# Expert numbers read at the top of a step, and the last batch's dispatch in another order

### Which function is being tuned?

```python
x = x + xattn(ctx_512, layernorm(x), Wq, Wk, gamma_raw)
h = layernorm(x).reshape(-1, H)                       # 2048 tokens
scores = sigmoid(h @ router_w)                        # 32 experts in 8 groups
# best 4 groups by their top two of (scores + bias), then the best 8 experts
top_k_index = top_k(masked, 8)
tkw = 2.5 * scores[top_k_index] / sum
routed = sum over the 8 of tkw * (silu(h @ w_gate[e]) * (h @ w_up[e])) @ w_down[e]
shared = silu(h @ sw_gate) * (h @ sw_up) @ sw_down
x = x + routed + shared
```

### What does the change do?

- Expert loop: PE, ACT and DVE read the step's expert numbers from `tile_info` at the top of a step; before, each was read just ahead of its use (on ACT and DVE the number for the conversion inside the branch).
- First block: the addition of the previous batch's fourth down block moves into the last batch's routing; the ranks, column counts, keys and the turning of the previous batch's `found` move to the second block; SP no longer waits at its end for the stores of the shares and the zeros (GpSimd waits for them later, as before).
- Second block: PE makes ranks and counts first; DVE finds keys first and goes through products, marks and lists in another order; the high part of the first expert's weights is converted earlier and that of the second later; the four down blocks write to four banks, the first ahead of the row listing, the fourth after the turning of the first two tiles' rows.
- `tab` and `onehot`, the operands of the row listing's matmuls, are f16.

```diff
-        tab = early("tab", [P, B, 2, P])
+        tab = early("tab", [P, B, 2, P], F16)
-        DB = (7, 5, 6, 7)
+        DB = ((7, 5, 6, 7),) * (B - 1) + ((6, 7, 5, 1),)
...
 first block, SP
-                sp.wait_ge(S["shares_stored"], 16 * B)
-                sp.wait_ge(S["zeroed"], 16)
...
 first block, PE, last batch
                         sum_marks(pe, p)
-                        s_gate_up(pe, b, 1, (0,))
-                        rank_tokens(pe, b)
-                        count_columns()
-                        s_gate_up(pe, b, 1, (1,))
-                        turn_found(pe, p)
+                        s_gate_up(pe, b, 1)
...
 first block, DVE, in routing
                         search_step(b + 1, 2)
+                    else:
+                        s_add(dve, b - 1, RT - 1)
...
-                    if p >= 0:
+                    if p >= 0 and more:
                         s_add(dve, p, 3)
...
                         s_product(dve, b, 0)
-                        find_keys(dve, ch, b)
...
-        onehot = sb("onehot", [P, 2 * B, NT])
+        onehot = sb("onehot", [P, 2 * B, NT], F16)
...
 second block, ACT
                 s_silu(act, b, 1)
+                s_high(act, b, 0)
                 copy_table(act, b - 1)
-                s_high(act, b, 0)
                 s_high(act, b, 1)
                 s_silu(act, b, 2)
+                convert_high(act, SH)
+                s_silu(act, b, 3)
                 s_high(act, b, 2)
+                s_high(act, b, 3)
                 copy_found(act, b)
-                s_silu(act, b, 3)
-                s_high(act, b, 3)
                 copy_table(act, b)
-                for e in range(AHEAD):
-                    convert_high(act, SH + e)
...
-                def next_weights(t):
-                    with act.If(info_of(act, 1, t) > 0):
-                        convert_high(act, info_of(act, 0, t) + (SH + AHEAD))
+                def next_weights(fresh, e):
+                    with act.If(fresh > 0):
+                        convert_high(act, e + (SH + AHEAD))
...
                 split_rows(0, 0)
                 split_rows(1, 1)
+                for e in range(1, AHEAD):
+                    convert_high(act, SH + e)
                 gates(0, 0)
...
                     s = i % 2
+                    fresh, e = info_of(act, 1, t), info_of(act, 0, t)
                     split_rows(t + 2, s)
-                    next_weights(t)
+                    next_weights(fresh, e)
...
 second block, DVE
+                find_keys(dve, ch, b)
+                s_product(dve, b, 1)
                 count_tiles()
                 mark(dve, b, 0)
                 mark(dve, b, 1)
-                s_product(dve, b, 1)
+                s_product(dve, b, 2)
+                find_slots()
                 mark(dve, b, 2)
+                s_product(dve, b, 3)
                 mark(dve, b, 3)
-                s_product(dve, b, 2)
                 round_uses()
-                find_slots()
                 list_tiles()
-                s_product(dve, b, 3)
+                s_add(dve, b, 0)
                 list_rows()
                 convert_low(dve, SH)
-                for i in range(RT):
+                for i in range(1, RT - 1):
                     s_add(dve, b, i)
-                for e in range(1, AHEAD):
-                    convert_low(dve, SH + e)
...
                 split_rows(1, 1)
-                gates(0, 0, 0)
+                s_add(dve, b, RT - 1)
+                for e in range(1, AHEAD):
+                    convert_low(dve, SH + e)
+                gates(0, 0, 0, info_of(dve, 0, 0))
...
                     s = x % 2
+                    fresh, e, next_e = info_of(dve, 1, t), info_of(dve, 0, t), info_of(dve, 0, t + 1)
                     split_rows(t + 2, s)
-                    next_weights(t)
-                    gates(t + 1, 1 - s, (x + 1) % XG)
+                    next_weights(fresh, e)
+                    gates(t + 1, 1 - s, (x + 1) % XG, next_e)
...
 second block, PE
                 b = B - 1
+                rank_tokens(pe, b)
+                count_columns()
+                turn_found(pe, b - 1)
                 s_gate_up(pe, b, 2)
-                s_gate_up(pe, b, 3, (0,))
+                s_gate_up(pe, b, 3)
                 sum_starts()
+                list_tiles()
                 sum_marks(pe, b)
-                s_gate_up(pe, b, 3, (1,))
-                list_tiles()
                 turn_found(pe, b)
+                s_down(pe, b, 0)
                 list_rows()
-                for i in range(RT):
+                for i in range(1, RT - 1):
                     s_down(pe, b, i)
                 pe.wait_ge(S["tables_ready"], 1)
-                pe.wait_ge(S["added"], TT)
...
+                pe.wait_ge(S["added"], TT - 3)
                 rows_T(0, 0, 0)
+                pe.wait_ge(S["added"], TT - 2)
                 rows_T(1, 1, 1)
-                gate_up_of(0, 0)
+                s_down(pe, b, RT - 1)
+                gate_up_of(0, 0, info_of(pe, 0, 0))
+                pe.wait_ge(S["added"], TT)
...
                     s = i % 2
+                    e, before_e = info_of(pe, 0, t + 1), info_of(pe, 0, t - 1)
                     rows_T(t + 2, s, (i + 4) % XG)
-                    gate_up_of(t + 1, 1 - s)
+                    gate_up_of(t + 1, 1 - s, e)
                     hidden_T(t, s)
-                    down_of(t - 1, 1 - s)
+                    down_of(t - 1, 1 - s, before_e)
```

More of the change, by code:

```diff
@@ L284, in s_down @@
             pe.wait_ge(S["s_lo"], SC * (b + 1))
-            if i == RT - 1:
+            if i == RT - 1 and b < B - 1:
                 pe.wait_ge(S["added"], RT * b + 1)
             pe.wait_ge(S["s_hid"], SC * (b + 1))
-            three(bank[DB[i]][:, :], lambda a, c: s_hT16[:, a, c, i * P:(i + 1) * P],
+            three(bank[DB[b][i]][:, :], lambda a, c: s_hT16[:, a, c, i * P:(i + 1) * P],
                   lambda w, c: dn16[:, c // IC, w, c % IC, :], SC).then_inc(S["s_down"], 1)
@@ L318, in s_add @@
             a = acc[:, RT * b + i, :]
-            nc.vector.scalar_tensor_tensor(a, bank[DB[i]][:, :], 1.0 / W_SCALE, a, ALU.mult, ALU.add).then_inc(S["added"], 1)
+            nc.vector.scalar_tensor_tensor(a, bank[DB[b][i]][:, :], 1.0 / W_SCALE, a, ALU.mult, ALU.add).then_inc(S["added"], 1)
         def rank_tokens(pe, b):
@@ L642, in logits @@
                     t.then_inc(S["logits_ready"], 1)
[L644 to L651, removed]
                 context_T(0)
@@ L1394, in split_rows, with gates @@
                                     ALU.subtract).then_inc(S["rows_low"], 1)
-                def gates(t, s, x):
-                    share = xg[:, x, bass.ds(info_of(dve, 0, t) + H, 1)]
+                def gates(t, s, x, e):
+                    share = xg[:, x, bass.ds(e + H, 1)]
                     dve.wait_ge(S["tile_silu"], t + 1)
@@ L1402, in gates, with next_weights @@
                                            ALU.mult, ALU.mult).then_inc(S["tile_hid"], 1)
-                def next_weights(t):
-                    with dve.If(info_of(dve, 1, t) > 0):
-                        convert_low(dve, info_of(dve, 0, t) + (SH + AHEAD))
+                def next_weights(fresh, e):
+                    with dve.If(fresh > 0):
+                        convert_low(dve, e + (SH + AHEAD))
                 def hidden(t, s):
@@ L1437, in _, with count_columns @@
             def _(pe):
+                def count_columns():
+                    pe.wait_ge(S["found_ready"], B - 1)
+                    for b in range(B):
+                        nc.tensor.matmul(bank[INFO][:, b:b + 1], earlier[:, b * RT:(b + 1) * RT, :].rearrange("p g e -> p (g e)"),
+                                         ones[:, 0:1], start=True, stop=True)
+                    nc.tensor.matmul(bank[INFO][0:E, B:B + 1], earlier[:, TT, :], ones[:, 0:1],
+                                     start=True, stop=True).then_inc(S["columns_ready"], 1)
                 def sum_starts():
@@ L1488, in rows_T, with gate_up_of @@
                     last.then_inc(S["rowsT_ready"], 1)
-                def gate_up_of(t, s):
-                    e = info_of(pe, 0, t)
+                def gate_up_of(t, s, e):
                     pe.wait_ge(S["weights_low"], e * (16 * PIECES) + (SH + 1) * (16 * PIECES))
@@ L1506, in hidden_T, with down_of @@
                     transposes(s).then_inc(S["tile_hidT"], 1)
-                def down_of(t, s):
-                    w_slot = (info_of(pe, 0, t) + SH) % WS
+                def down_of(t, s, e):
+                    w_slot = (e + SH) % WS
                     pe.wait_ge(S["tile_hlo"], t + 1)
@@ L1515, in down_of @@
                           lambda w, c: dn16[:, bass.ds(w_slot, 1), w, c, :].rearrange("p a n -> p (a n)"), IC).then_inc(S["tile_down"], 1)
+                pe.wait_ge(S["added"], TT - 3)
                 rows_T(0, 0, 0)
+                pe.wait_ge(S["added"], TT - 2)
                 rows_T(1, 1, 1)
```

(14 more changed lines are left out.)

### What does the profiler show before the change?

One profiled execution on the slowest core, in us unless ns is written; L12 is line 12 of the kernel. 1 busy time (PEld: TensorE's weight loads), 2 busy tenths in 40 slices (PEclk: granted clock), 3 DMA queues, 4 the chain that ended last, 5 costly groups with the idle time before them and its releaser, 6 DMA issues.

```text
span 1050.9 us, 21209 instructions
## 1 busy us (share of the span) xinstructions
PE 915.5 (87%) x4604; PEld 493.5 (47%) x4605; DVE 577.8 (55%) x1321; ACT 490.8 (47%) x994; POOL 430.3 (41%) x348
## 2 busy tenths in 40 slices
PE   4259688888777999999999999999999999999994
PEld 1144354535343555555545544545545554545542
DVE  5958798889775334446453454444454445454331
ACT  5376472743032443446454454444455454463331
POOL 2011001110023555554665554545555564655653
PEclk8569888797888999999999999999999999999998
DMA  5211020111227687778888778778778788877654
GB/s 160 89 41 52 16 84 35 41 43 41 71 94 264 139 186 177 165 174 211 185 187 177 172 174 202 143 204 183 167 201 190 219 183 219 183 168 135 126 105 74
DMA packets 90271, 149.27 MB, mean 142 GB/s; under 512 B 9649, under 2 KB 46769, under 8 KB 90225
## 3 DMA queue, kind: packets, MB, share of 16 engines
q0 software_dynamic: 33120, 80.64, 39.3%
q1 hardware_dynamic: 57104, 68.13, 19.6%
HBM read 101.55 MB, written 47.20 MB: 142 GB/s over the span
## 4 chain that ended last, share of the span: by engine, by line
PE 54%; issue 6%; DVE 4%; ACT 3%; DVEq 2%; ACTq 2%; DMA 0%; POOL 0%; SPq 0%; POOLq 0%
PE bank L258 46%; PE bank L1487 5%; PE bank L1478 3%; ACT gu L240 2%; DVEq L1170 2%; ACTq L1170 1%; DVE gu L247 1%; DVE hid L1401 1%; PE bank L1459 0%; DVE mark_p L400 0%; ACT xgT L1257 0%; DVE mark_q L407 0%; DMA stage_dn<-in_L_ffn_w_down_dram 0%; DVEq L247 0%; ACTq L240 0%
## 5 line engine op out<-in xcount | busy, mean ns | idle before, releaser
L258 PE MATMUL bank<-gu,xgT 128*128 x1764 | 407.6, 381 | 10.3 <-issue 7.0
L1213 POOL DMA_INDIRECT out_dram<-y,ids_i x145 | 235.5, 1624 | 276.0 <-DMA out_dram<-y,ids_i 143.1
L258 PEld LDWEIGHTS bank<-gu,xgT 128*128 128x128 f16 x1764 | 172.7, 98 | 190.6 <-issue 18.2
L258 PE MATMUL bank<-dn,hT 128*128 x870 | 211.7, 379 | 15.3 <-issue 15.3
L1393 DVE TENSOR_TENSOR xgT<-bank,xgT 128x512 f16<-128x512 f32 x148 | 101.8, 688 | 166.2 <-ACT xgT L1257 166.2
L1201 POOL DMA_INDIRECT xg<-xrows,ids_i x153 | 158.7, 1037 | 64.0 <-issue 39.3
L1401 DVE SCALAR_TENSOR_TENSOR hid<-bank,xg,silu 128x256 f32<-128x256 f32 x147 | 70.8, 482 | 169.8 <-ACT silu L1263 163.9
L1263 ACT ACTIVATE silu<-bank 128x256 f32<-128x256 f32 x147 | 55.7, 379 | 206.7 <-PE bank L258 204.9
L1282 ACT ACTIVATE y<-bank 128x512 f32<-128x512 f32 x145 | 86.9, 599 | 125.4 <-PE bank L258 125.4
L258 PEld LDWEIGHTS bank<-dn,hT 128*128 128x128 f16 x870 | 84.8, 98 | 89.7 <-issue 22.2
L247 DVE SCALAR_TENSOR_TENSOR gu<-stage_gu,gu (+1 forms) x64 | 75.5, 1221 | 56.0 <-ACT gu L240 56.0
(11 more groups left out here) (217 smaller groups left out, 770.6 us busy)
## 6 DMA issues: line engine op xcount, KB each, us to landing
stage_gu<-in_L_ffn_w_gate_dram SPq DMA_DIRECT2D x32, 512.0 KB
stage_gu<-in_L_ffn_w_up_dram SPq DMA_DIRECT2D x32, 512.0 KB
stage_dn<-in_L_ffn_w_down_dram SPq DMA_DIRECT2D x32, 512.0 KB
x_sb<-in_x_dram SPq DMA_DIRECT2D x4, 1024.0 KB, 6.6
xrows<-adj SPq DMA_DIRECT2D x4, 1024.0 KB, 4.2
out_dram<-acc SPq DMA_DIRECT2D x4, 1024.0 KB, 4.7
xg<-xrows,ids_i POOLq DMA_INDIRECT x153, 4.4
out_dram<-y,ids_i POOLq DMA_INDIRECT x145, 5.1
```

Of the source, the lines that this page charges most:

```text
L258: last = nc.tensor.matmul(out_ap, stationary(a, c), moving(w, c), start=(c == 0 and (a, w) == parts[0]), stop=(c == chunks - 1 and (a, w) ...
L1213: g_.indirect_dma_start(out, bass.IndirectOffsetOnAxis(ap=ids_i[:, t:t + 1], axis=0), y[:, t % YS, :], None, compute_op=ALU.add).then_inc( ...
```

### What were the times without the change?

| | |
|---|---|
| time, median of 3 (us) | 1054.2 (1052.93 to 1055.31) |
| profiled execution, its time (us) | 1052.7 |
| its span (us) | 1050.9 |
| PE busy | 915.5 us, 87% |
| DVE busy | 577.8 us, 55% |
| ACT busy | 490.8 us, 47% |
| POOL busy | 430.3 us, 41% |
| mean granted TensorE clock | 0.935 |

### What was predicted before the run?

It took the kernel as bound by TensorE, hardly stopping in the expert loop, and by a serial chain between routing and loop. 1054 less 13 for the loop and 10 for the chain gave 1031 us, range 1018 to 1044.

### Faster or slower?

New time over old: 0.9892, so faster.

The changed kernel took 1043.79 us (median of four runs, 1041.34 to 1044.36), the kernel before 1054.76 us (median of four, 1052.93 to 1055.89): a ratio of 0.9892, 95% interval 0.9873 to 0.9911. That is 11 us less; 23 were forecast, and the time lies just inside the upper end of the stated range, 1044.

A forecast was written before the change was run, and what follows sets the result against it.

The forecast's parts named there:

- 13 us forecast for the loop: Expert loop: 10 us off the idle time ahead of the two products and 3 off the wait for hid.
- 10 of the 22.3 us of idle time: Expert loop, TensorE: reading expert numbers at a step's top takes 10 us off unexplained idle time ahead of both products.
- keeping 12 of the 22.3 us: Expert loop: only 10 of the 22.3 us go, since after each backward jump the reads stay bare.
- 3 us from the wait for hid: Loop, ahead of hid's transposes: 3 of 6.5 us go, as the two weight-converting engines read their numbers earlier.
- The slower way: Loop: two reads at each step's top, bare for about 0.3 us in 145 steps, cost 44 us: 1075 us; slower, chance 0.08.
- 10 us forecast for the stretch between the routing and the loop: Serial chain before the loop: 10 us off in all, as the gather awaits the listing and the second weight conversion moves later.
- The listing in half precision: Between routing and loop: the row listing's 4.74 us falls to about a quarter, 3.5 us less.
- one down block runs ahead of it: Between routing and loop: one down block ahead of the listing, one covering the first rows' split, help save about 4 us.
- The 4 us expected of the idle 5.0 us behind the blocks: Between the down blocks' end and the first expert product: about 4 of some 5.0 us go.
- 2 to 3 were estimated: Between routing and loop: keys and ranks without the longer wait at the block's end may bring 2 to 3 us more.

### Why the prediction missed half of the gain

**The main cause of the 11 us is the new order of the last batch's work, not the reads.** With the order alone the kernel took 1042.32 us against 1051.95 before in the same series, a ratio of 0.9910 (0.9894 to 0.9926), about 9.5 us; with the reads alone 1048.57, a ratio of 0.9965 (0.9952 to 0.9979), about 3.5 us; both together gave 0.9892 (0.9873 to 0.9911), which isn't clear of the order alone. So of the 13 us forecast for the loop the reads alone brought 3.5. In the changed kernel's trace the work between the routing and the loop begins 4.5 us earlier, and the first expert product behind it takes 2.75 us instead of 5.23.

**The step that failed: 10 of the 22.3 us of idle time ahead of the two expert products would go, because an expert number read at the top of a step is there before the stall.** Nothing of it went. In the plain loop the idle time that no semaphore explains was 3.1 us ahead of gate and up and 14.9 us ahead of down; after the change it is 0 there and 18.7 us ahead of the turning of the rows, the first work behind the reads. The forecast looked at one step as if it began fresh. But a step's top is the end of the step before, and stands 1.5 us of matmuls behind the wait for hid, the wait that uses up TensorE's lead. The two reads in a row come too late to be covered by that one down block: at the expert change at 692 us of the changed kernel they ended at 694.30 us, and the block's matmuls at 694.00. Where TensorE hasn't stalled, the reads cost nothing: a plain step takes 4.54 us in both kernels. With both reads moved ahead of the wait for hid, beside the 2.6 us of the gate-and-up product, and nothing else changed, the idle time fell from 18.7 to 1.3 us and the kernel took 1026.45 us, 0.9746 (0.9727 to 0.9765) of the time before. So the idle time is the reads, and what counts is on which side of the wait they stand. The Trainium skill, in "Advanced Engine Details and Errata", section Sequencer and Instruction Queues, says that a sequencer pushes engine instructions into a queue and executes control instructions itself; the traces agree as far as a read is free while the queue holds matmuls and bare once it has run dry. In "DMA: Bandwidth & Descriptors", section Latency and other measured facts, the Trainium skill puts a floor of about 600 ns under a tensor_load. The measurement, which decides here, is lower for the load alone: a median of 302 ns on TensorE's sequencer in the changed kernel, and some 0.6 us with the register operations behind it; the gaps behind one read were 0.47 to 0.65 us in the plain loop before, those behind two 0.26 to 1.43 after.

**The reason given for keeping 12 of the 22.3 us was wrong too.** The forecast put it down to the loop's backward jumps. The plain loop makes 17 passes of eight steps; the trace before has 28 gaps ahead of down in it, of 0.47 to 0.65 us, and only five of them lie in the first step of a pass. All 28 lie in the step behind one in which ScalarE began to convert weights. They belong to the expert changes, in which hid comes late.

**Right: 3 us from the wait for hid.** It fell from 4.1 to 1.4 us in the plain loop, and to 1.1 with the reads alone. That this is the earlier reads of ScalarE and VectorE is argued; no run moved theirs alone.

**The slower way did not come, except perhaps at the end.** Two reads bare for 0.3 us in every step would have cost 44 us; they cost none in the plain steps. The stretch of the last eight steps, all but its first in a condition, took 43.4 us instead of 41.6, 42.8 to 43.4 in all four kernels with the reads at the top, and 40.7 in the changed kernel with its reads put back. That is one trace of each kernel.

**The 10 us forecast for the stretch between the routing and the loop came out near in sum (9.5 with the order alone, by the medians), but by luck: its terms did not come as forecast.** In the traces the plain loop, which opens with the turning of tile 4's rows, starts 6.4 us earlier in the changed kernel and 6.2 with the order alone. The listing in half precision went from 4.74 to 0.74 us, 4.0 less where 3.5 were forecast. But the 4.74 ran in stretches with a granted clock of 0.53 and 0.61 and the 0.74 in one with 0.87; with no block ahead of it and the clock at 0.50 the listing took 1.29 us, 3.45 less, so that the forecast size was right and the rest is the clock.

That "one down block runs ahead of it" was counted as a gain, and it was a loss: the block stands on the way to the row numbers and took 4.38 us, as TensorE had just waited for marks and ran at the granted clock 0.50. So the listing and the four down blocks together took no less TensorE time than before (15.7 us, before 15.4). The 4 us expected of the idle 5.0 us behind the blocks did not come either: between the listing and the first expert product TensorE stood idle for 4.0 us before and 3.8 after, now 2.9 of them for the gather.

What the changed kernel did gain there is that the listing and the down blocks began 4.5 us earlier (301.80 us, before 306.27), where 2 to 3 were estimated, and that the first expert product took 2.75 us instead of 5.23, as the clock had risen by then, which no term held. With the down block behind the listing the row numbers came at 304.3 us, against 308.1 in the changed kernel and 312.4 before; the first product started at 315.41 instead of 322.24 us, and the time was 0.9848 (0.9834 to 0.9861) of that before. The page "TensorE: Matmul & The Clock Gate" of the Trainium skill, section What's actually happening, says that the default is the throttled clock and that activity releases it; the trace agrees, with 0.50 behind the two stretches in which TensorE was busy for 0.59 and 0.63 of 4 us, and 1.00 in the plain loop.

Not split further: how much of the order's gain came from the keys and ranks in the second block, how much from the earlier addition in the routing (the idle time ahead of the last batch's second gate-and-up block went from 5.16 to 0.87 us), how much from the shorter wait at the block's end.

### What carries over to other kernels?

A value that an engine's instruction stream reads is to be read ahead of the wait that stalls this engine, beside long work already queued, and not at a place that merely looks early in the source: in a loop, the top of a step lies behind the last step's stall. Before work is put into a gap ahead of a chain, see that the work is no longer than the gap, at the clock that TensorE will have there. And an idle time "for nothing that the profile shows" that vanishes from one group should be looked for in the next, before the gain is counted.

### Not expected of the hardware

- One read of an expert number adds nothing to a step of 4.54 us as long as TensorE has not run out of queued matmuls, and leaves it idle for 0.47 to 0.65 us once it has, even where the wait that used up the lead shows as only 0.17 us (0.65 us idle, at 806 us of the trace before).
- The last batch's first and fourth down blocks, 12 matmuls of 128x512 each, took 4.38 and 5.20 us in the changed kernel, at the lower clock or as it rose again; the fourth took 2.75 us at the full clock, in the kernel with the first block behind the row listing, in which TensorE had work during the gather.
